# More columns of source logits by gather, fewer by one-hot products, in a graph attention layer

### Which function is being tuned?

```python
xn = layernorm(x)                                # (3125, 1024)
xp = (xn @ W).reshape(N, 4, 256)
a_src = einsum('nhc,hc->nh', xp, att_src)        # 4 logits for each node
a_dst = einsum('nhc,hc->nh', xp, att_dst)
e = leaky_relu(a_src[src] + a_dst[dst], 0.2)     # edges and self loops
ee = exp(e - segment_max(e, dst)[dst])
alpha = ee / segment_sum(ee, dst)[dst]
out = relu(segment_sum(xp[src] * alpha[:, :, None], dst) + bias)
x = x + out
x = x + linear_mx(layernorm(x))                  # weight and input on a 6-bit grid, blocks of 32
```

### Which lines change?

Five units fewer are computed, 60 instead of 65, so 300 columns come from one-hots and 92 from gathers. Tile 0 keeps 4 units. Tiles 1 to 10 had 6 units each and tile 11 had one; now tiles 1 to 10 have 5 each and tile 11 has 6. GpSimd issues 24 gathers ahead of the first divide instead of 19, and 17 after each multiply instead of 16, until all are issued.

```diff
 UCOLS = 5
-UNITS = 65
+UNITS = 60
 SIDE = UNITS * UCOLS
 SIDE_COLS = EC - SIDE
 BATCHES = -(-UNITS // 2)
...
-    FIRST_UNITS, NEXT_UNITS, PLACES, BUSY = 4, 6, 7, 11
-    SIDE_AHEAD, SIDE_TURN = 19, 16
+    FIRST_UNITS, PLACES, BUSY = 4, 7, 11
+    SIDE_AHEAD, SIDE_TURN = 24, 17
...
     def units(t):
-        a = 0 if t == 0 else min(UNITS, FIRST_UNITS + NEXT_UNITS * (t - 1))
-        return range(a, min(UNITS, FIRST_UNITS + NEXT_UNITS * t))
+        until = lambda t: min(UNITS, FIRST_UNITS + (UNITS - FIRST_UNITS) * t // BUSY)
+        return range(0 if t == 0 else until(t - 1), until(t))
```

### What did one profiled run look like?

One profiled execution on the slowest core, in us unless ns is written; L12 is line 12 of the kernel. 1 busy time (PEld: TensorE's weight loads), 2 busy tenths in 40 slices (PEclk: granted clock), 3 DMA queues, 4 the chain that ended last, 5 costly groups with the idle time before them and its releaser, 6 DMA issues. The chain is left out here.

```text
span 1360.7 us, 29337 instructions
## 1 busy us (share of the span) xinstructions
PE 1277.5 (94%) x10053; PEld 896.0 (66%) x10053; DVE 1070.2 (79%) x2221; ACT 987.8 (73%) x2239; POOL 747.8 (55%) x677
## 2 busy tenths in 40 slices
PE   7898888999999789999999899999997799999997
PEld 5776444554445368888888788888886344555443
DVE  6998899889844478888888788888886977777771
ACT  3666888885456388999889799899995566666661
POOL 1000767662248387777777777777773344444441
PEclk9899999999999899999999999999999899999999
DMA  7795585553464689999999999999998576777743
GB/s 260 236 302 196 169 309 196 182 163 125 157 214 173 230 322 382 383 370 369 373 365 376 384 401 369 377 339 371 374 370 336 161 193 189 191 189 190 187 101 53
DMA packets 111554, 361.54 MB, mean 266 GB/s; under 512 B 22108, under 2 KB 22892, under 8 KB 111156
## 3 DMA queue, kind: packets, MB, share of 16 engines
q0 software_dynamic: 68192, 225.42, 47.3%
q1 hardware_dynamic: 39860, 133.38, 28.4%
q10 hardware_dynamic: 3360, 0.91, 0.2%
HBM read 297.76 MB, written 72.82 MB: 272 GB/s over the span
## 5 line engine op out<-in xcount | busy, mean ns | idle before, releaser
L1800 PE MATMUL sum_ps<-xg,wgt 128*128 128x256 f16 x4992 | 559.5, 273 | 17.3 <-DMA xg<-d_xp,tables 8.4
L1771 ACT ACTIVATE wgt<-hot,tables 128x128 f16<-128x128 f16 x1664 | 502.5, 388 | 73.7 <-DVE hot L1715 62.9
L1800 PEld LDWEIGHTS sum_ps<-xg,wgt 128*128 128x128 f16 x4992 | 471.8, 98 | 73.5 <-DMA xg<-d_xp,first_idx 9.1
L1696 POOL DMA_INDIRECT xg<-d_xp,tables x404 | 417.4, 1033 | 127.6 <-issue 118.5
L1569 PE MATMUL xp_ps<-acc 128*128 128x512 f16 x1152 | 263.6, 381 | 7.0 <-DVE acc L1122 4.3
L1755 DVE TENSOR_TENSOR acc<-sum_ps,acc 128x1024 f32 x220 | 269.1, 1223 | 1.1 <-issue 1.0
L2198 PE MATMUL fmm_ps<-xg,tables 128*128 128x512 f16 x1200 | 263.1, 379 | 1.4 <-DVE tables L2027 1.4
L2198 PEld LDWEIGHTS fmm_ps<-xg,tables 128*128 128x128 f16 x1200 | 117.4, 98 | 137.8 <-issue 1.9
L1569 PEld LDWEIGHTS xp_ps<-acc 128*128 128x128 f16 x1152 | 109.4, 98 | 128.3 <-issue 4.5
L1726 DVE TENSOR_TENSOR wgt<-hot,tables 128x512 f16<-128x512 f16 x416 | 157.9, 419 | 0.0
L1929 POOL TENSOR_TENSOR tables<-tables,finv 128x1024 f32<-128x1024 f32 x24 | 45.9, 1913 | 131.8 <-DVE finv L2015 131.8
(11 more groups left out here) (328 smaller groups left out, 1590.8 us busy)
## 6 DMA issues: line engine op xcount, KB each, us to landing
d_xnT<-acc SPq DMA_DIRECT2D x25, 512.0 KB, 3.6
own_row<-d_own SPq DMA_DIRECT2D x25, 512.0 KB, 4.7
wdT<-in_x_dram SPq DMA_DIRECT2D x24, 512.0 KB, 5.0
acc<-d_xnT SPq DMA_DIRECT2D x24, 512.0 KB, 5.2
d_xp<-acc SPq DMA_DIRECT2D x24, 512.0 KB
d_own<-acc SPq DMA_DIRECT2D x24, 512.0 KB
xr<-in_x_dram SPq DMA_DIRECT2D x24, 512.0 KB, 6.9
out_dram<-acc SPq DMA_DIRECT2D x24, 512.0 KB, 7.0
```

Source lines behind the costliest of these rows:

```text
L1696: nc.gpsimd.indirect_dma_start(out=xg[s][u][:, :, :].rearrange("p a n -> p (a n)"), out_offset=None, in_=d_xp, in_offset=bass.IndirectOffs ...
L1771: last = nc.scalar.activation(wgt[k % WB][:, u, h, :], hot[k % TURN][:, u, :], ACT.Copy, scale=col(numT[:, h, :], u, q))
L1800: last = nc.tensor.matmul(sum_ps[s][:, h * C:(h + 1) * C], w[:, u, a * HEADS + h, :], x[u][:, b, h * C:(h + 1) * C], start=(u == 0 and h % ...
```

### How long did it take before?

| what | value |
| --- | --- |
| median of three runs | 1363.19 us |
| the profiled execution's own time | 1362.72 us |
| its span in the trace | 1360.7 us |
| TensorE matmul busy | 1277.5 us, 94% |
| VectorE busy | 1070.2 us, 79% |
| ScalarE busy | 987.8 us, 73% |
| GpSimd busy | 747.8 us, 55% |
| gathers of columns into `side` | 67, 67.8 us busy |
| one-hot matmuls into `gat_ps` | 650, 39.4 us busy |

### What was expected?

The prediction took GpSimd's longer gather list, which VectorE's spread_heads and then TensorE wait for, as the bound: about 19 us later, plus up to 2 for the clock, less little slack, 1363.2 + 20 = 1383 us, range 1376 to 1389.

### What happened to the run time?

Run time went up by 1.7%.

The changed kernel took 1386.52 us (median of eight runs) against 1362.93 us of the kernel before in runs beside it: the ratio is 1.0171, 95% interval 1.0159 to 1.0182, so it is 1.7% slower. The profiled execution took 1387.16 us, with a span of 1385.4 us.

A forecast was written before the change was run, and what follows sets the result against it.

The forecast's parts named there:

- The length of GpSimd's list: GpSimd: 92 gathers cost 121 us, four divide-multiply rounds 20 to 24; last gather issued at 330 to 334.
- The copy at 333, 19 us late: VectorE's copy from side, behind the gathered columns, moves from 313.92 to about 333, some 19 us later.
- No slack behind the wait: TensorE from tile 14 runs almost without gaps and cannot absorb the wait; the end moves by about 19 us.
- Up to 2 us for TensorE's clock: TensorE's clock may drop in the idle stretch, adding up to 2 us to the end, less little slack.
- 8 to 10 us gained by five units fewer up to tile 11, and swallowed: Fewer units relieve TensorE, VectorE and ScalarE up to tile 11, 8 to 10 us; the wait for gathers swallows it.
- The rival at 1354 us: Gathers done before tile 12 asks, or TensorE has enough tiles prepared; 9 us gain remains: 1354 us; faster given 0.05.

The follow-up runs named there:

- the units alone: The change's 60 units and spread, but only 67 gathers, 19 ahead and 16 a turn as before, the other 25 columns repeating gathered ones: 1363.86 us, 1.0012 of before.

### Why the prediction held in its direction and range, and where its terms missed

The main cause of the measured outcome: VectorE's `spread_heads` in tile 12 waits for all 92 gathered columns, and GpSimd issues the last of its 92 gathers, with four divides and multiplies between them, 30 us later than it issued the last of the 67 (333.97 against 303.77). VectorE was ready at 319.4 and stood 16.9 us; the low parts that TensorE's tiles 13 and 14 need lie behind that wait in VectorE's order, TensorE stood 17.1 us, and nothing after it had slack. With all 92 gathers issued but only the first 75 waited for and read, the kernel took 1.0058 of before instead of 1.0171, so the wait is 15.4 us of the 23.6. With the added gathers alone on the kernel before, units untouched, it took 1.0185.

**The length of GpSimd's list: right.** The prediction took 1.31 us for a gather and 5 to 6 us for each divide and multiply with the rounding between, and put the last gather's issue at 330 to 334. It was issued at 333.97. A gather took 1.31 us with its gap. From the divide to the next gather the four turns took 5.2, 9.0, 5.4 and 5.5 us, 25 in all where 20 to 24 were counted; the second was long because GpSimd stood 5.1 us for ScalarE.

**The copy at 333, 19 us late: mis-sized.** It stood at 337.04, 23.1 us late. The prediction counted nothing between the last gather's issue and the copy. The gather's own 0.9 us, its landing (its instruction ended at 334.91, and VectorE went on at 336.28) and the 0.8 us instruction ahead of the copy make 3.1 us; the landing had been named, but not counted. The Trainium skill says, in Perfetto Trace Analysis, section DMA Instruction — SWDGE (GPSIMD), that the end which the profiler shows for such a DMA is the end of building its descriptors, and not that of moving the data; the trace agrees, with its 1.4 us between the two. The list also ended at the late edge of its range. The copy came 4 us later than forecast, and the 1 us that the forecast added for the clock, less slack, was not needed; that is 3 of the 3.5 us by which 1386.5 lies above 1383.

**No slack behind the wait: right.** Tile 14 began 22.9 us late and the stage ended 22.9 us late. In all eight traces the stage's last low part comes 148 to 150 us behind the start of `spread_heads`, whatever held `spread_heads` up:

| kernel | `spread_heads` starts, us | last low part of the stage, us | between |
| --- | --- | --- | --- |
| before | 313.12 | 461.49 | 148.4 |
| the change | 336.28 | 484.40 | 148.1 |
| 92 gathers with the 65 units of before | 336.52 | 484.76 | 148.2 |
| the change, 20 gathers ahead and 18 a turn | 335.81 | 483.91 | 148.1 |
| the change, last 17 gathers not waited for | 318.53 | 466.66 | 148.1 |
| 60 units, 67 gathers | 316.75 | 466.58 | 149.8 |
| the same, first divide six gathers earlier | 311.93 | 460.30 | 148.4 |
| 60 units, 67 gathers, six units a tile | 308.05 | 457.36 | 149.3 |

The Trainium skill, PSUM — Partial Sum Buffer, section Engine vs sequencer instructions, calls the queues of ScalarE, VectorE and GpSimd strictly first in, first out. By that rule the low part of tile 13 can't pass the waiting `spread_heads` although nothing of it depends on the gathers, and the trace agrees: it starts at 345.78, right behind the scans and the low part of tile 11's product.

**Up to 2 us for TensorE's clock: there, but it cost nothing.** After standing 17.1 us TensorE took 12.75 us instead of 10.52 for the matmuls of tile 13. They ended at 359.9, and tile 14 had to wait for its low part from VectorE until 360.35 in any case, which had worked without a gap since 336.28.

**8 to 10 us gained by five units fewer up to tile 11, and swallowed: swallowed, but wrong in size.** The 60 units with 67 gathers (the other 25 columns left out), six units a tile as before, took 0.9974 of before: 3.5 us. Spread as in the change they took 1.0012: nothing. The estimate came without a sum. The lighter tiles did win about what it says, 3.4 us up to tile 3 and 5.5 in tiles 6 to 10 of the trace after, but it had no term for what gives this back. Tile 11 has six units instead of one, came out 3.8 us longer, and with 67 gathers 17.3 us passed from the end of tile 10 to `spread_heads` instead of 9.3. An earlier tile 5 finds GpSimd's first divide not done: ScalarE stood 6.8 us for it and TensorE 6.9 us behind ScalarE. The rival at 1354 us, the gathers done in time and 9 us left over, was therefore not to be had: even with no wait for gathers at all, the best of these kernels is 3.5 us under before.

The steps add up by their ratios, in this order: 60 units at six a tile -0.26%, the even spread +0.38%, the 25 further gathers issued in turns of 24 and 17 but not waited for +0.46%, the wait for all of them +1.13%; together +1.71%. The two middle steps compare ratios from different sets of runs or ratios that lie close, and their intervals leave about 0.2% on each. The cause of the 0.46% is not known: in the traces of those two kernels the stage ends at the same time. How the spread's cost divides between tile 5 and tile 11 is only partly shown. With the first divide six gathers earlier the stall of tile 5 went from the trace, and the time was 0.999 of before (0.9973 to 1.0006), which is neither clearly less than with the stall nor the whole gain; `spread_heads` then came 1.2 us earlier than before, and with six units a tile 5.1 us. The 1.8 us by which the stages behind this one were longer in the trace after is not traced to a cause; in the eight traces they took between 895 and 901 us.

### What carries over to other kernels?

Work moved to an engine with low busy share is free only until the point where somebody reads its result: add up that engine's list up to there, with everything that stands between in its order, and set it against the time at which the reader asks. In the kernel before the last gather was issued at 303.8 us and the reader asked at 313.1, which leaves some 7 us after its landing, room for about five gathers; 25 were added. When work is taken off some tiles, look at where the rest of it goes: six units in the tile right ahead of the reader cost about what ten lighter tiles won. And look at what else hangs on the same list: with the 25 gathers alone added, the first divide came 3.9 us later and stopped ScalarE for 3.7 us, and through it TensorE, seven tiles before the wait for the gathers.

### What did the runs show of the hardware?

TensorE's clock came back late after both stalls. The windows of the kernel after (us, busy us and count of each engine, then the granted clock, DMA share, GB/s), over the stall of tile 5 and over that of tile 12:

```profile
220.00:227.00 7.00, 0.07 (x2) 0.08 (x3) 3.94 (x3) 3.89 (x4) 5.41 (x4) 0.89 0.02 1
227.00:231.00 4.00, 4.00 (x18) 1.94 (x19) 2.83 (x5) 3.49 (x3) 3.09 (x4) 0.50 0.73 251
...
347.00:350.00 3.00, 2.84 (x7) 1.05 (x8) 3.00 (x3) 3.00 (x5) 2.45 (x1) 0.50 0.98 358
350.00:353.00 3.00, 3.00 (x11) 1.19 (x10) 2.97 (x4) 2.04 (x2) 0.89 (x1) 0.72 0.31 124
353.00:356.00 3.00, 3.00 (x16) 1.37 (x14) 2.97 (x4) 0.00 (x0) 1.06 (x1) 1.00 0.00 0
```

A granted clock of 0.50 is the level of 1.2 GHz. After an idle stretch of 7 us it cost 2.2 us over 24 matmuls (7.57 us against 5.34 for 24 in a row in the tile before), and after 17 us of idleness 2.2 us over 48.

The start of GpSimd's list also moved from one execution to the next: its first gather came at 188.97 before, at 189.91 after, and at 193.61 with the units alone, where GpSimd had stood 8.2 us for the store of the sources' indices instead of 4.0. With all 92 gathers, 20 ahead of the first divide and 18 a turn, the four runs lay between 1377 and 1386 us, and the traced one, whose list began at 193.04, was the slowest; that such shifts make the spread is not shown, as the others have no trace.
